# The last query group scaled on VectorE in step 8 of the opening in place of step 12

### What does this kernel compute?

```python
# x: (1, 256, 512), ctx: (1, 4096, 256); 16 heads of 128
def xattn(hidden, ctx, Wq, Wk, Wv, Wo, gq, gk):
    q = (hidden @ Wq).reshape(B, Sq, H, D)
    k = (ctx @ Wk).reshape(B, Skv, H, D)
    v = (ctx @ Wv).reshape(B, Skv, H, D)
    q = rmsnorm(q, gq)          # q * rsqrt(mean(q*q, -1) + eps) * gq
    k = rmsnorm(k, gk)
    attn = softmax(einsum('bqhd,bkhd->bhqk', q, k) / sqrt(D))
    return einsum('bhqk,bkhd->bqhd', attn, v).reshape(B, Sq, H * D) @ Wo

x = x + xattn(layernorm(x), ctx, ...)
x = x + self_attention(layernorm(x), ...)   # 16 heads of 32
x = x + mixture_of_experts(layernorm(x), ...)
```

### What does the change do?

The entry of the table that places the scaling of group 3 moves from step 12 to step 8. Within its step the operation stands behind the running maximum and the weight splits. Nothing else differs.

```diff
         Q_SQUARE = {0: 1, 3: 2, 6: 3}
         Q_SUMS = {1: 1, 4: 2, 6: 3}
         Q_RMS = {2: 1, 5: 2, 7: 3}
-        Q_SCALE = {-2: 0, 2: 1, 5: 2, 12: 3}
+        Q_SCALE = {-2: 0, 2: 1, 5: 2, 8: 3}
         Q_TURN = {-1: (0, 1), 3: (2, 3), 6: (4, 5), 13: (6,), 14: (7,)}
```

### Where does the old version spend its time?

The page is one execution under the profiler, slowest core; times in us unless marked ns, Lnnn a source line. Parts: engine busy times, 40 slices in busy tenths (PEclk is TensorE's granted clock), DMA queues, the critical chain, the costliest instruction groups (busy, mean ns, idle before and its releaser), DMA issues.

```text
span 985.7 us, 21292 instructions
## 1 busy us (share of the span) xinstructions
PE 950.7 (96%) x7882; PEld 696.2 (71%) x7882; DVE 773.2 (78%) x1039; ACT 781.1 (79%) x1406; POOL 348.1 (35%) x315
## 2 busy tenths in 40 slices
PE   8998999999999999999999999999998999799997
PEld 4555777777878777787777778777786675355553
DVE  5897988888888887878888887878889658656663
ACT  4899999999999999999999998988996536334542
POOL 2456443444444444444344343434540015400000
PEclk9999999999999999999999999999999999899999
DMA  8930100000000000000000000000056340038862
GB/s 275 241 104 12 34 13 1 11 0 11 0 11 0 11 11 0 11 0 11 0 11 0 11 11 0 11 1 13 1 184 203 95 152 1 1 104 233 246 190 54
DMA packets 72060, 56.06 MB, mean 57 GB/s; under 512 B 47248, under 2 KB 59792, under 8 KB 72016
## 3 DMA queue, kind: packets, MB, share of 16 engines
q1 hardware_dynamic: 71584, 55.21, 20.0%
q10 hardware_dynamic: 432, 0.26, 0.1%
HBM read 43.66 MB, written 0.52 MB: 45 GB/s over the span
## 4 chain that ended last, share of the span: by engine, by line
PE 82%; DVE 9%; ACT 4%; issue 3%; DMA 2%; POOL 1%; POOLq 0%; ACTq 0%; DVEq 0%; SPq 0%
PE bank L1548 10%; PE bank L1551 10%; PE bank L1550 10%; PE bank L1358 7%; PE bank L1360 7%; PE bank L1359 7%; PE bank L1512 5%; PE bank L1514 5%; PE bank L1513 5%; PE bank L1493 2%; PE bank L1387 1%; PE bank L1752 1%; PE bank L1753 1%; PE bank L1754 1%; PE bank L1453 1%
## 5 line engine op out<-in xcount | busy, mean ns | idle before, releaser
L656 POOL TENSOR_TENSOR ksq<-ksq 128x512 f16<-128x512 f32 x128 | 162.2, 1267 | 391.7 <-ACT ksq L780 391.7
L1548 PE MATMUL bank<-ctx_hi,p 128*128 128x257 f16 x1024 | 280.9, 274 | 2.4 <-DVE p L1123 1.9
L1551 PE MATMUL bank<-ctx_hi,p 128*128 128x257 f16 x1024 | 278.9, 272 | 0.0
L1550 PE MATMUL bank<-ctx_lo,p 128*128 128x256 f16 x1024 | 277.3, 271 | 0.5 <-issue 0.5
L822 ACT ACTIVATE scores<-bank,r_key 128x256 f32<-128x256 f32 x512 | 200.4, 484 | 0.0
L1094 DVE SCALAR_TENSOR_TENSOR k<-bank,k 128x512 f16<-128x512 f32 x128 | 88.2, 689 | 94.3 <-ACT k L793 94.3
L1123 DVE TENSOR_TENSOR p<-scores,p 128x1024 f16<-128x1024 f32 x128 | 155.8, 1217 | 7.1 <-ACT p L808 5.8
L1115 DVE TENSOR_TENSOR scores<-scores,maxrow 128x1024 f32<-128x1024 f32 x128 | 157.4, 1230 | 0.5
L666 POOL TENSOR_TENSOR r_key<-norm,half_neg 128x4 f32<-128x4 f32 x128 | 150.5, 1176 | 20.1 <-DVE norm L1088 19.3
L842 ACT ACTIVATE scores<-scores 128x1024 f32<-128x1024 f32 x128 | 137.8, 1077 | 10.1 <-DVE scores L1115 8.4
L808 ACT ACTIVATE p<-scores 128x1024 f16<-128x1024 f32 x128 | 134.9, 1054 | 6.9 <-PE bank L1551 6.5
(11 more groups left out here) (191 smaller groups left out, 1500.8 us busy)
## 6 DMA issues: line engine op xcount, KB each, us to landing
gu_raw<-in_L_ffn_w_gate_dram SPq DMA_DIRECT2D x8, 704.0 KB, 5.4
gu_raw<-in_L_ffn_w_up_dram SPq DMA_DIRECT2D x8, 704.0 KB, 6.5
wo_x<-in_L_xattn_Wo_dram SPq DMA_DIRECT2D x1, 4096.0 KB, 14.9
wd_raw<-in_L_ffn_w_down_dram SPq DMA_DIRECT2D x8, 512.0 KB, 7.3
ctx32a<-in_ctx_dram SPq DMA_DIRECT2D x4, 512.0 KB, 9.8
wv<-in_L_xattn_Wq_dram SPq DMA_DIRECT2D x2, 1024.0 KB, 8.8
ctx32b<-in_ctx_dram SPq DMA_DIRECT2D x4, 512.0 KB, 5.5
wd_raw<-in_L_ffn_w_down_dram SPq DMA_DIRECT2D x8, 192.0 KB, 7.6
```

Of the source, the lines that this page charges most:

```text
L656: pool.tensor_tensor(out=ksq16[:, a, 1, :], in0=ksq[:, :], in1=ksq16[:, a, 0, :], op=ALU.subtract).then_inc(s.sq_lo, 1)
L1548: mm(dst[:, 0:CD + 1], p16[:, a, 0, kt, cols], ctx_hi[:, tile, 0:CD + 1], start=j == 0 and kt == 0, stop=False)
L1550: mm(dst[:, 0:CD], p16[:, a, 0, kt, cols], ctx_lo[:, tile, :], start=False, stop=False)
L1551: last = mm(dst[:, 0:CD + 1], p16[:, a, 1, kt, cols], ctx_hi[:, tile, 0:CD + 1], start=False, stop=j == NCH - 1 and kt == PER - 1)
```

### What were the times without the change?

| what | value |
|---|---|
| median of 3 runs | 987.47 us (985.12 to 987.99) |
| the profiled execution's own time | 987.39 us |
| its span | 985.7 us |
| PE busy | 950.7 us (96%) |
| DVE busy | 773.2 us (78%) |
| ACT busy | 781.1 us (79%) |
| POOL busy | 348.1 us (35%) |

### What did the forecast say?

The prediction took TensorE's wait of 1.99 us in the opening as what the change frees, with ScalarE's two gaps limiting the gain to 1.32 us: 987.47 - 1.3 = 986.2 us, range 984.7 to 987.6.

### What happened to the run time?

About level: a run takes 0.18% less time than it did.

| | changed kernel | kernel before |
|---|---|---|
| median, first comparison | 985.53 us (983.61 to 988.05, 20 runs) | 987.48 us (985.12 to 989.42, 20 runs) |
| ratio, first comparison | 0.9982, interval 0.9976 to 0.9988 | |
| median, second comparison | 984.97 us (983.51 to 986.61, 11 runs) | 986.37 us (984.27 to 988.47, 23 runs) |
| ratio, second comparison | 0.9977, interval 0.9968 to 0.9987 | |
| profiled execution: time, span | 986.14 us, 984.4 us | 987.39 us, 985.7 us |

The account below looks back on a forecast made before the run.

Parts of the forecast that it names:

- Where the change acts: In the opening, TensorE's transposes wait 1.99 us for the last group's scaling on VectorE; moving it removes that wait.
- Step 8 is free: Scaling adds 1.22 us on VectorE before the column-maximum reduction, delays the norm read at most 0.35 us, should leave TensorE alone.
- The way by which the prediction had the change lose: Scaling in step 8 delays first fold and row maximum by 0.35 us, later gain is swallowed: 987.8 us; slower 0.02.
- Not all of the 1.99 us survives: ScalarE, gapless up to 104, gains only its 0.90 and 0.42 us waits for TensorE, 1.32 us.
- How far VectorE comes forward: VectorE at 107.05 follows ScalarE's key copy and so moves by the same 1.3 us.
- The shift reaches the end whole: Behind TensorE's wait at 112.59, no further TensorE waits in the steady stages, so the 1.3 us shift reaches the end.
- The size: Whole kernel: 1.3 us less, 986.2 us, 0.13% down; within 0.3% 0.91, faster by over 0.3% 0.07.

### Why was the prediction right in its result, and where its steps missed?

The main cause: the scaling of the last query group, 1.22 us, was taken out of a stretch in which VectorE has no gap (94.27 to 106.05 in the trace before), and near whose end stands the split of a query pair that TensorE needs. TensorE's position in the heads behind the opening moved 1.03 us earlier, by one trace each; every shift here is less the 0.17 us by which the changed kernel's trace ran early ahead of the change ("the offset"). A second trace of the changed kernel showed +0.01 us, and agrees once a stretch at half the granted clock is counted that took 1.70 us, of which 0.62 us went into a shorter wait. That TensorE had waited 1.99 us for the scaling before is where VectorE's lateness showed, and not what the change was worth. With the scaling in step 11, the dependency freed all the same but the work still in a full step, the wait came back as 2.27 us one step on, the position moved by +0.24 us, and the time was 987.09 us against 986.46 us (ratio 1.0006, interval 0.9997 to 1.0015). Of what was lost there, 0.97 us is a collision with GpSimd (below); what the load alone costs in step 11 was not isolated. With the scaling in step 8 and an equal operation put back in step 12, the time gained nothing (ratio 1.0018), but the position was only 0.45 us later than in a trace of the changed kernel with a like stretch at half clock. So the load is shown to take a part of the gain back; that it takes all of it is not.

- **Where the change acts** (TensorE's transposes of the pair turned in step 13 wait 1.99 us for the scaling): right. They moved 2.15 us earlier, the 1.99 us and 0.16 us by which waiting matmuls had failed to overlap.
- **Step 8 is free**: right. The scaling there took 1.92 us and not 1.22 us, and the norm read came 0.90 us later where the prediction had 0.35 us; the next key split didn't move, since it waits for ScalarE anyway (its gap fell from 1.80 us to 0.92 us). The way by which the prediction had the change lose, a later column maximum that delays the exponentials, is closed too: the reduction came 1.85 us later (from 76.03 to 77.71, and the 0.17 us of offset), and the row maximum behind it, at 79.88 before and 79.71 after, moved by nothing but the offset. With the operation cut to 128x32 elements, 0.89 us in place of 1.92 us, the kernel took 985.63 us against 984.97 us with the full one, so the 1.03 us brought nothing; and with an operation of full size added in step 8 of the kernel before, the transposes of step 13 stood where they had stood, 23.38 us behind the start of the norm products at 77 us, against 23.35 us.
- **Not all of the 1.99 us survives**: right, but the step that named the limit missed. The prediction had ScalarE's gaps, 0.90 + 0.42 = 1.32 us, as the bound for VectorE, and TensorE waiting about 1.0 us for the split of the last pair at 112.59. ScalarE's key copy of step 14 moved more than that, from 106.42 to 104.46, 1.79 us less the offset: where ScalarE has no wait its operations overlap (the square at 103.51 starts 0.33 us before the exponential ahead of it ends), and the gaps as the profile counts them leave that out. The 1.00 us of waiting came earlier, in step 14, behind the split of the pair before the last, which shares its PSUM bank with the last pair. In each of the six traces (of eight) with this wait, TensorE starts 0.10 to 0.11 us after the split ends that it waits for. There was none at 112.59 any more. Whether another PSUM bank for the last pair would bring more was not tried.
- **How far VectorE comes forward**: this split moved from 105.24 to 104.17, 0.90 us less the offset. The removed operation had put the next one off by 1.13 us (99.01 to 100.14); 0.52 us of it went into the gap ahead of the next key split (0.44 us of waiting for ScalarE), and 0.30 us came back, as the subtraction behind it takes 1.22 us and not 1.52 us. TensorE before started 0.24 us behind the end of that split, where it now starts 0.10 us behind it, and 0.90 + 0.14 = 1.04 us.
- **The shift reaches the end whole**: right up to about 650 us. With TensorE's waits at the end of the opening (0.32 us less at 112.59, 0.32 us more at 122.54) it stays at 1.03 us; behind 650 us it varies by half a microsecond (1.30 us at the column maximum at 659 us, 0.79 us at that at 744 us), and at the last matmul it is 0.92 us (979.21 against 980.30, less the offset).
- **The size**: predicted 1.3 us, 986.2 us; measured 985.53 us and a ratio that stands for 1.2 to 2.4 us. The traces account for 1.0 us. That the predicted 1.3 us came so near is in part luck: they were ScalarE's two gaps added up, and neither these gaps nor the wait at 112.59 set the shift. A part of what the times have beyond 1.0 us goes with the granted clock of the runs. In the second comparison the changed kernel's runs had a mean clock of 0.9949 and those of before 0.9937. The medians at a clock of 0.995 are 984.98 us (6 runs) and 986.28 us (9 runs), 1.3 us apart, where all runs are 1.4 to 2.3 us apart by medians and ratio. What makes up the last 0.3 us is open, and whether the change has a hand in the clock was not tried.

Why the scaling took 1.92 us in step 8 shows beside GpSimd's timeline in the changed kernel:

```profile
75.55 1.15 POOL L656 TENSOR_TENSOR ksq<-ksq 128x512 f16<-128x512 f32 x1
76.66 1.99 POOL L666 TENSOR_TENSOR r_key<-norm,half_neg 128x4 f32<-128x4 f32 x1
```

The scaling started at 75.86, inside GpSimd's subtraction (to 76.70), and ended 1.08 us behind that; GpSimd's next operation then took 1.99 us and not 1.00 us and ended 0.87 us behind the scaling. The 128x32 operation took 0.89 us, to 76.80, again until GpSimd was done. They ran one after the other. The Trainium skill ("SBUF — State Buffer", SBUF: two separate sides) says that a VectorE operation with two SBUF inputs and a GpSimd operation that reads SBUF take turns on a shared pair of ports, each for its whole instruction. These rows agree, by 1.92 us against 1.22 us and 1.99 us against 1.00 us.

The same pairing fits the 0.30 us that the removal in step 12 gave back: before, the scaling at 99.01 held GpSimd's subtraction, and this, ending at 101.25, held VectorE's next operation with two SBUF inputs, which ended 1.08 us behind it. GpSimd and VectorE in the kernel before:

```profile
99.16 2.09 POOL L656 TENSOR_TENSOR ksq<-ksq 128x512 f16<-128x512 f32 x1 [2.20 <-ACT ksq L780]
```

```profile
100.81 1.52 DVE L1115 TENSOR_TENSOR scores<-scores,maxrow 128x1024 f32<-128x1024 f32 x1
```

And it fits the 0.97 us lost with the scaling in step 11. There VectorE came late to a weight split, which has two SBUF inputs, and met GpSimd's subtraction; the same split takes 0.69 us in the kernel before and in the changed one. GpSimd and VectorE:

```profile
99.00 1.16 POOL L656 TENSOR_TENSOR ksq<-ksq 128x512 f16<-128x512 f32 x1 [1.39 <-ACT ksq L780]
```

```profile
99.04 1.66 DVE L1027 SCALAR_TENSOR_TENSOR wv<-tT,wv 128x512 f16<-128x512 f32 x1
```

### What carries over to other kernels?

When an engine waits for one operation of another, ask what else it will want from that engine in the next steps: if the other engine works there without a gap, freeing the one dependency can merely move the wait (here to 2.27 us one step on), and the work taken out of the full stretch counts too. Look also at what the engine then meets: a VectorE operation that came 0.8 us later met one of GpSimd and took 0.97 us longer. Put such work in a step behind which its engine idles anyway, even if that is several steps ahead of its use. At effects of 0.1%, read the shift from the start of one instruction in both traces, look first for stretches of half clock between, and don't take a control kernel with an instruction more for neutral.

### What did the runs show of the hardware that had not been expected?

A stretch at half the granted clock (1.2 GHz) lay in the opening in four of eight traces, between 84 and 91 us in three and between 100 and 106 us in the fourth, and took up to 1.7 us from TensorE's position. It was not the only one of an execution: in the 6 us from 846 us on, the mean granted clock was 0.50 to 0.80 in all eight. Where TensorE had waits behind it, they shrank: 1.00 us to 0.38 us in the two traces of the changed kernel.

At the end of the loop over the heads VectorE stands idle with nothing that the trace shows as its releaser, and how long differs. The changed kernel, a second execution of it, and the kernel before with an operation added in step 8, by their timelines:

```profile
730.50 1.23 DVE L1123 TENSOR_TENSOR p<-scores,p 128x1024 f16<-128x1024 f32 x1 [1.78 <-issue]
```

```profile
731.28 1.22 DVE L1123 TENSOR_TENSOR p<-scores,p 128x1024 f16<-128x1024 f32 x1 [1.32 <-issue]
```

```profile
732.96 1.23 DVE L1120 TENSOR_TENSOR scores<-scores,maxrow 128x1024 f32<-128x1024 f32 x1 [2.42 <-issue]
```

It was 1.28 us before, and 1.78 and 1.32 us in two executions of the same changed kernel, so part of it belongs to the execution. In the two kernels with one VectorE instruction more (the operation added in step 8, and the one put back in step 12) it was 2.42 and 2.72 us, and stood one operation earlier; behind it TensorE waited 1.1 to 1.4 us longer than before. Both kernels came out 1.8 us slower than before, and this may be a part of it, but that is not shown: with the scaling in step 11, with the same number of instructions as before, it was 2.69 us, and TensorE as late behind it, while that kernel's runs were only 0.6 us longer. What VectorE waits for there stays open, and with it why the added operation made the runs slower, though TensorE lost nothing by it in the opening. The Trainium skill ("Runtime: NRT & Kernel Launch", Instruction fetch mechanics) says that an engine's instructions are fetched in blocks while it executes; no run here shows whether that is the cause.
